# Two short attentions: tokens stored in three pieces, and the loads of later batches moved to GpSimd's queue

**Profiler page.** How to read it: one execution, slowest core, us unless ns; L and a number is a source line. 1 busy time by engine, 2 the same in 40 slices (tenths; PEclk the granted TensorE clock), 3 DMA queues, 4 the chain that set the end, 5 groups by cost and what they waited for, 6 DMA issues and landing times. The chain is left out here.

```text
span 4896.1 us, 77611 instructions
## 1 busy us (share of the span) xinstructions
PE 4044.6 (83%) x29323; PEld 2220.6 (45%) x29323; DVE 3492.3 (71%) x5389; ACT 2513.1 (51%) x3544; POOL 1396.9 (29%) x1033
## 2 busy tenths in 40 slices
PE   5659796999999999999968986848995768888883
PEld 3645334666656666666643333423443432222231
DVE  5469444899897777878764455757774658888868
ACT  2133242666666666666641233534663446777772
POOL 0000300677776666666657012000000100000000
PEclk5579897999999999999978997978996788999996
DMA  0024001111110000000013016325540433223300
GB/s 19 1 104 161 40 0 45 47 48 41 44 45 1 14 1 14 14 1 1 1 60 135 0 38 137 49 46 83 83 63 4 100 73 57 50 45 57 49 2 9
DMA packets 144610, 218.52 MB, mean 45 GB/s; under 512 B 20442, under 2 KB 109036, under 8 KB 143556
## 3 DMA queue, kind: packets, MB, share of 16 engines
q1 hardware_dynamic: 136548, 197.22, 17.4%
q0 software_dynamic: 6528, 16.42, 1.4%
q10 hardware_dynamic: 1184, 0.12, 0.0%
HBM read 154.00 MB, written 56.69 MB: 43 GB/s over the span
## 5 line engine op out<-in xcount | busy, mean ns | idle before, releaser
L3116 POOL TENSOR_TENSOR arena<-arena 128x512 f32<-128x512 f32 (+1 forms) x768 | 1149.5, 1498 | 528.2 <-ACT arena L3072 468.1
L2544 ACT ACTIVATE arena<-ps 128x1024 f32<-128x1024 f32 (+1 forms) x688 | 703.3, 1023 | 318.6 <-PE ps L2469 307.8
L3132 DVE TENSOR_TENSOR arena<-arena 128x1024 f32<-128x1024 f32 (+1 forms) x448 | 703.8, 1607 | 7.9 <-ACT arena L3099 5.9
L2562 DVE TENSOR_REDUCE arena<-ps 128x2 f32<-128x826 f32 (+1 forms) x576 | 564.8, 981 | 167.0 <-PE ps L2415 159.1
L3157 DVE TENSOR_TENSOR arena<-ps,arena 128x512 f32<-128x512 f32 (+1 forms) x768 | 527.8, 689 | 118.7 <-ACT arena L3066 87.5
L2415 PE MATMUL ps<-arena 48*128 48x413 bf16 (+3 forms) x1920 | 432.2, 331 | 132.4 <-DVE arena L2562 67.8
L3066 ACT ACTIVATE arena<-ps 128x1024 f32<-128x1024 f32 (+1 forms) x448 | 411.0, 960 | 214.6 <-PE ps L2993 214.6
L3072 ACT ACTIVATE arena<-arena 128x1024 f32<-128x1024 f32 (+1 forms) x448 | 429.6, 993 | 107.0 <-DVE arena L3132 104.2
L2993 PE MATMUL ps<-arena 64*128 64x256 f32 (+1 forms) x3328 | 425.2, 391 | 18.8 <-ACT arena L3094 12.4
L2488 PE MATMUL ps<-arena 128*9 128x256 f32 (+2 forms) x5504 | 430.9, 385 | 10.9 <-ACT arena L2532 8.0
L2974 PE MATMUL ps<-arena 128*128 128x256 f32 (+1 forms) x1664 | 419.6, 384 | 0.8 <-DVE arena L3140 0.8
(11 more groups left out here) (649 smaller groups left out, 5847.6 us busy)
## 6 DMA issues: line engine op xcount, KB each, us to landing
wide_keys<-arena SPq DMA_DIRECT2D x27, 800.5 KB, 3.5
arena<-wide_keys SPq DMA_DIRECT2D x27, 800.5 KB, 4.3
arena<-in_ctx_feat SPq DMA_DIRECT2D x12, 1601.0 KB, 10.6
arena<-ctx_parts SPq DMA_DIRECT2D x96, 200.1 KB
arena<-ctx_parts SPq DMA_DIRECT2D x192, 100.1 KB
arena<-in_ctx SPq DMA_DIRECT2D x16, 768.0 KB
arena<-diff_att_stack SPq DMA_DIRECT2D x60, 192.0 KB
ctx_parts<-arena SPq DMA_DIRECT2D x24, 400.2 KB, 3.8
```

The source lines that it names most:

```text
L2544: act.activation(self.prob[0:rows, u % 3, :], self.ps[0:rows, 2 * (u % 2):2 * (u % 2) + 2, :].rearrange("p n c -> p (n c)"), ACT.Exp).then ...
L2562: ins = dve.tensor_reduce(dst[:, :, j // 2], self.ps[:, 4:6, 0:hi - lo], AX.X, ALU.max)
L3116: pool.tensor_tensor(acc[0:rows, u % 2, :], before, sc[0:rows, u % 2, t, :], ALU.add).then_inc(added, 1)
L3132: dve.tensor_tensor(e, e, mb[0:rows, u % 2, None, :].to_broadcast([rows, n, 2 * S]), ALU.subtract).then_inc(sub_done, 1)
```

**Timings so far.**

- median of 3 runs: 4905.21 us
- profiled execution, and its span: 4897.87 us, 4896.1 us
- busy in the span: PE, DVE, ACT, POOL: 83%, 71%, 51%, 29%
- first attention: first projection, first look, first score: 2914.71, 2963.20, 2990.23 us
- first attention, 2930 to 2940 us: DMA share, GB/s: 0.99, 289
- first attention, 3060 to 3080 us: PE busy, granted clock: 17.65 of 20 us, 1.00
- second attention: first look: 3841.47 us

**Computes.**

```python
# layer 2 (two sets of queries and keys)
q0, q1, k0, k1, v = proj(wq0), proj(wq1), proj(wk0), proj(wk1), proj(wv)
s0 = einsum('bhqd,bhkd->bhqk', q0, k0) * scale - bias + causal
s1 = einsum('bhqd,bhkd->bhqk', q1, k1) * scale - bias + causal
diff_weights = softmax(s0) - lamb * softmax(s1)
heads = einsum('bhqk,bhkd->bhqd', diff_weights, v)
# layer 3 (one set)
q, k, v = split(x @ W_attn + b_attn, 3)
attn = softmax(where(causal, einsum('bhqd,bhkd->bhqk', q, k) / sqrt(8), MASK_VALUE))
out = einsum('bhqk,bhkd->bhqd', attn, v)
```

**Modification.** The tokens are projected, split and stored in three pieces, 0 to 256, 256 to 1024 and 1024 to 2048, and no longer in two of 1024. Batch 0 then waits for piece 0 alone, batches 1 to 3 for piece 1, batches 4 to 7 for piece 2. The loads of batches 1 to 7 go from the sync engine's queue to GpSimd's, each behind the landing of the batch before it; piece 2 is stored behind the loads of batch 2. The sync engine's queue keeps the high parts of pieces 0 and 1, batch 0's queries and the maximum rows.

```diff
-        self.jobs = [(c, r, side) for c in range(2) for r in range(sets) for side in range(2)]
+        self.pieces = ((0, S), (S, 2 * BANK), (2 * BANK, T))
+        self.jobs = [(c, r, side) for c in range(3) for r in range(sets) for side in range(2)]
...
         self.pool_fixed(pool, 0)
-        self.store_chunk(pool, 0, (1, 2), self.stored)
+        self.store_piece(pool, 0, (1, 2), self.stored)
         self.load_side(pool, 0, 1, s["keys_loaded"])
-        for r in range(1, self.ring):
+        self.pool_fixed(pool, 1)
+        self.store_piece(pool, 1, (1, 2), self.stored)
+        self.pool_load(pool, 1)
+        for r in range(2, self.ring):
             self.pool_fixed(pool, r)
-        self.store_chunk(pool, 1, (0, 1, 2), self.stored)
+        self.pool_load(pool, 2)
+        self.store_piece(pool, 2, (0, 1, 2), self.stored)
+        for b in range(3, B):
+            self.pool_load(pool, b)
...
     def load_side(self, eng, b, side, done):
-        if b % 4 == 0:
+        if b in (0, 1, 4):
             self.wait_stored(eng, b)
...
-    def sp_load(self, sp, b):
+    def pool_load(self, pool, b):
         s = self.sem
-        sp.wait_ge(s["stacks_loaded"], self.loads * 16 * b - self.loads * 8)
+        if b >= 2:
+            pool.wait_ge(s["stacks_loaded"], self.loads * 16 * (b - 1))
         if b >= self.ring:
-            sp.wait_ge(s["scored_b"], 2 * (b - self.ring + 1) * self.per_batch)
+            pool.wait_ge(s["scored_b"], 2 * (b - self.ring + 1) * self.per_batch)
         for side in range(2):
-            self.load_side(sp, b, side, s["stacks_loaded"])
+            self.load_side(pool, b, side, s["stacks_loaded"])
...
     def run_sp(self, sp):
-        self.store_chunk(sp, 0, (0,), self.stored_sp)
-        self.load_side(sp, 0, 0, self.sem["stacks_loaded"])
-        self.sp_load(sp, 1)
+        self.store_piece(sp, 0, (0,), self.stored_sp)
+        self.load_side(sp, 0, 0, self.sem["queries_loaded"])
+        self.store_piece(sp, 1, (0,), self.stored_sp)
         for p in range(self.pairs):
             self.sp_rows(sp, p)
-            b = p // self.per_batch + 2
-            if p % self.per_batch == 1 and b < B:
-                self.sp_load(sp, b)
```

More of the change, by code:

```diff
@@ L3722, in __init__ @@
         names = ("w_loaded", "masks_loaded", "masks_ready", "fixed_ready", "projected", "high_ready",
-                 "rest_ready", "mid_ready", "low_ready", "own_ready", "v_ready", "stacks_loaded", "keys_loaded", "looked_a", "looked_b",
+                 "rest_ready", "mid_ready", "low_ready", "own_ready", "v_ready", "stacks_loaded", "queries_loaded", "keys_loaded", "looked_a", "looked_b",
                  "free_a", "free_b", "half_look", "half_score", "split_ready", "turned_max", "rows_ready", "max_loaded",
@@ L3729, in __init__ @@
         self.stored = [st.sem(f"stored_{k}") for k in range(len(self.jobs))]
-        self.stored_sp = [st.sem(f"stored_sp_{k}") for k in range(2 * sets)]
+        self.stored_sp = [st.sem(f"stored_sp_{k}") for k in range(4 * sets)]
         dram = st.env.nc.dram_tensor
@@ L3792, in slots_of, with part_of, rest_of, got_of @@
         return ring_slot[:, 8 * x:8 * (x + 1), :]
-    def store_chunk(self, eng, c, parts, done):
+    def part_of(self, i, n):
+        c, r, side = self.jobs[i]
+        lo, hi = (x % (2 * BANK) for x in self.pieces[c])
+        return self.part[:, c // 2 * 2 * self.sets + 2 * r + side, n, lo:hi or 2 * BANK]
+    def rest_of(self, i):
+        lo, hi = self.pieces[self.jobs[i][0]]
+        return self.rest[:, i % 2, 0:hi - lo]
+    def got_of(self, i):
+        lo, hi = self.pieces[self.jobs[i][0]]
+        return self.ps[:, 2 * (i % 4):2 * (i % 4) + 2, :].rearrange("p n c -> p (n c)")[:, 0:hi - lo]
+    def store_piece(self, eng, c, parts, done):
         s = self.sem
-        cols = slice(c * 2 * BANK, (c + 1) * 2 * BANK)
-        for i, (chunk, r, side) in enumerate(self.jobs):
-            if chunk != c:
+        lo, hi = self.pieces[c]
+        cols = slice(lo, hi)
+        for i, (piece, r, side) in enumerate(self.jobs):
+            if piece != c:
                 continue
@@ L3806, in store_chunk @@
                     dst = self.stack[r][side][e, terms[0]:terms[-1] + 1:step, :, cols].rearrange("r x t -> x r t")
-                    src = self.part[64 * e:64 * (e + 1), i, n, None, :].to_broadcast([64, len(terms), 2 * BANK])
+                    src = self.part_of(i, n)[64 * e:64 * (e + 1), None, :].to_broadcast([64, len(terms), hi - lo])
                     eng.dma_start(dst, src).then_inc(done[i], 16)
@@ L3812, in wait_stored @@
         for i, job in enumerate(self.jobs):
-            if job[0] == b // 4:
-                if b == 0:
+            if job[0] == {0: 0, 1: 1, 4: 2}[b]:
+                if b < 4:
                     eng.wait_ge(self.stored_sp[i], 32)
@@ L3866, in pe_front @@
                 pe.wait_ge(s["rest_ready"], i - 3)
-            for n in range(2):
-                ins = pe.matmul(ps[:, 2 * (i % 4) + n, :], self.W(("wq", "wk")[side])[:, r * D:(r + 1) * D],
-                                x_feat[:, (2 * c + n) * BANK:(2 * c + n + 1) * BANK], start=True, stop=True)
+            lo, hi = self.pieces[c]
+            for n, col in enumerate(range(lo, hi, BANK)):
+                end = min(col + BANK, hi)
+                ins = pe.matmul(ps[:, 2 * (i % 4) + n, 0:end - col], self.W(("wq", "wk")[side])[:, r * D:(r + 1) * D],
+                                x_feat[:, col:end], start=True, stop=True)
             ins.then_inc(s["projected"], 1)
@@ L3882, in pe_look_a @@
         if m % (2 * self.per_batch) == 0:
-            pe.wait_ge(s["stacks_loaded"], self.loads * 16 * (b + 1) - self.loads * 8)
             if b == 0:
+                pe.wait_ge(s["queries_loaded"], self.loads * 8)
                 pe.wait_ge(s["keys_loaded"], self.loads * 8)
+            else:
+                pe.wait_ge(s["stacks_loaded"], self.loads * 16 * b)
             if b < self.ring:
@@ L4024, in act_front @@
     def act_front(self, act):
-        s, ps = self.sem, self.ps
-        jobs = self.jobs
+        s, jobs = self.sem, self.jobs
         def mid(i):
             act.wait_ge(s["rest_ready"], i + 1)
-            act.activation(self.part[:, i, 1, :], self.rest[:, i % 2, :], ACT.Copy).then_inc(s["mid_ready"], 1)
+            act.activation(self.part_of(i, 1), self.rest_of(i), ACT.Copy).then_inc(s["mid_ready"], 1)
         for i, (c, r, side) in enumerate(jobs):
             act.wait_ge(s["projected"], i + 1)
-            got = ps[:, 2 * (i % 4):2 * (i % 4) + 2, :].rearrange("p n c -> p (n c)")
             if self.bias:
-                ins = act.activation(self.part[:, i, 0, :], got, ACT.Identity, bias=self.W(("bq", "bk")[side]))
+                ins = act.activation(self.part_of(i, 0), self.got_of(i), ACT.Identity, bias=self.W(("bq", "bk")[side]))
             else:
-                ins = act.activation(self.part[:, i, 0, :], got, ACT.Copy)
+                ins = act.activation(self.part_of(i, 0), self.got_of(i), ACT.Copy)
             ins.then_inc(s["high_ready"], 1)
@@ L4079, in low @@
             dve.wait_ge(s["mid_ready"], i + 1)
-            dve.tensor_tensor(self.part[:, i, 2, :], self.rest[:, i % 2, :], self.part[:, i, 1, :], ALU.subtract
+            dve.tensor_tensor(self.part_of(i, 2), self.rest_of(i), self.part_of(i, 1), ALU.subtract
                               ).then_inc(s["low_ready"], 1)
@@ L4086, in dve_front @@
                 dve.wait_ge(s["low_ready"], i - 1)
-            got = ps[:, 2 * (i % 4):2 * (i % 4) + 2, :].rearrange("p n c -> p (n c)")
             scalar, op = (self.W(("bq", "bk")[side]), ALU.add) if self.bias else (1.0, ALU.mult)
-            dve.scalar_tensor_tensor(out=self.rest[:, i % 2, :], in0=got, scalar=scalar, in1=self.part[:, i, 0, :],
+            dve.scalar_tensor_tensor(out=self.rest_of(i), in0=self.got_of(i), scalar=scalar, in1=self.part_of(i, 0),
                                      op0=op, op1=ALU.subtract).then_inc(s["rest_ready"], 1)
```

**Effect.** New time over old: 0.9962, so close to no change.

The changed kernel took 4895.17 us (median of 20 runs) beside 4913.29 us for the kernel before (20 runs): ratio 0.9962, 95% interval 0.9952 to 0.9973. That is about 18.7 us faster (0.0038 x 4913.29), with 13 to 24 us inside the interval. One of the 20 runs of the changed kernel took 12843.92 us at a mean granted clock of 0.432, and the ratio leaves it out. The profiled execution took 4890.64 us, with a span of 4888.8 us.

What follows compares the result with a forecast made beforehand. TensorE was taken to idle on transfers in both attentions' openings and to set the pace later. Gains of 16 (first attention), 5 (second) and 2 (later rounds), 23 us of 4905, gave 4882 us, range 4867 to 4898.

Steps and rivals of the forecast that it cites:

- the class held likeliest: Whole kernel: a time within 0.5% of the kernel before, chance 0.48; faster by over 0.5% had 0.44, slower 0.08.
- The mechanism of the opening: Openings of both attentions: TensorE idles on transfers; smaller first stores and rows leaving when ready shorten its waits.
- The opening of the first attention: First attention: first score some 19 us earlier, less 3 us allowed for a late batch 1, leaving 16 us.
- The forecast first look: First attention, TensorE's first look at batch 0: about 9 us earlier through the smaller first stores.
- the wait for GpSimd's first stores: First attention: GpSimd's wait until the first stores land shrinks from 14.70 to about 5 us.
- the rows' landing: First attention, ahead of the first score: the first maximum rows land about 8 us after leaving, as before.
- Batch 1 being late: First attention: batch 1's loads must wait for piece 1 and GpSimd's issues; 3 us allowed as loss.
- The later rounds: Rounds after the openings: the sync queue without loads may take off 2 us of small waits.
- the way to the other side: GpSimd's queue brings batch 1 late and piece 2's stores hold up rows among scores: about 4912 us; slower had chance 0.08.
- The second attention: Second attention's opening: 5 us won from the smaller stores and the earlier batch 1; no load blocked the rows there.

**Why the prediction was right in the sum and wrong in its terms.**

The forecast was 4882 us against 4905.21, 23 us or 0.47% faster; measured were 0.38%, about 18.7 us, inside the range given and in the class held likeliest, within 0.5%. The mechanism of the opening was right; that the sum came so close is partly luck, as gains that were sized too small offset a loss that the sum left out. In what follows the first look is TensorE's first pass over products for their maxima, the first score the pass that needs these maxima as rows, and piece 2 the tokens 1024 to 2048.

**The main cause.** The first attention's opening no longer waits for the stores of 1024 tokens, nor do its first maximum rows wait behind batch 1's loads. Neither part does all of it alone. With three pieces but the loads on the sync engine's queue the kernel took 4909.72 us (ratio 1.0000); with the loads moved but two chunks, 4906.45 us (0.9980); with both, 0.9962. The split brings the first look forward by 11.1 us, in the run with the split alone by 12.3 us, and that time is only kept if the rows can follow it: with the split alone TensorE then stood 30.66 us at the first score. The move brings the first score another 13 us closer to the first look (51.44 - 37.37 = 14.1 us instead of 75.52 - 48.49 = 27.0).

**The opening of the first attention was under-sized.** Forecast was a first score 19 us earlier; it came 24.1 us earlier. The forecast first look, 9 us earlier, was 11.1. One term that was mis-sized was the wait for GpSimd's first stores: estimated as about 5 us, it measured 1.85. The other was the rows' landing, priced at the 8 us of before: ScalarE copied the first maxima to rows at 2961.62 us and could copy the next at 2967.62, so the first rows' trip took 6 us at most, issues included.

**Batch 1 being late did not happen.** The 3 us allowed for it in the first attention were not spent; no look waited for a transfer there. Batch 1's loads met the rows instead: beside them the third score waited 1.23 us.

**The later rounds were forecast with the wrong sign.** This is the step that failed. The sum had 2 us to win there, because the sync queue no longer carries loads. Instead the waits for maximum rows behind the first score rose from 0.29 to 8.35 us up to the 11th score, and TensorE's busy time on the way there from 36.12 to 41.44 us, at a granted clock of 0.74 instead of 0.85: 13.2 us of the 24.1 were given back. The larger part has its cause in piece 2's stores, which now pass among the scores. With these stores left out the kernel took 4871.8 us (ratio 0.9919), and the first attention ended 8.8 us earlier, some 7 us of it gained after the point where the stores had begun; with them moved behind batch 3's loads the waits of 1.93 and 5.19 us at the seventh and the ninth score were gone, and waits of up to 2.33 us came at the 11th to the 15th, behind the stores. The forecast named this mechanism, but only as the way to the other side, and its sum held nothing for it. Some 4.4 us of the 13.2 stay without the stores; the waits that are left fall beside the loads of batches 1 to 3 on GpSimd's queue, which no run isolated.

**The second attention.** Forecast 5 us, measured 7.0: the first score came 10.5 us earlier, 9.2 us of it with the first look, by the smaller first piece. The rows had not waited behind loads there before, but here too it took both parts: with the split alone that score came only 1.9 us earlier, with the move of the loads alone 1.1 us. By the end 3.5 us were given back, and as much returned when piece 2's stores were left out (3.5 us) or came later (3.4 us).

So 16 + 5 + 2 = 23 us stood for what was 24.1 + 10.5 gained and 12.9 + 3.5 given back (counted to the ends of the two attentions: 24.1 - 11.2 and 10.5 - 7.0): the gains were too small in the forecast and the loss was missing.

The queue of its own did not shield the rows from traffic. On this the Trainium skill's page "DMA: Bandwidth & Descriptors", section "Queues, rings and completion order", says that each DMA engine takes turns between the queues that have work for it, a packet at a time. The trace agrees that the engines are shared: from 2998 to 3010 us GpSimd's queue had 98.0% of the 16 engines' time and the sync engine's 0.5%, and the rows' trip, below 7.33 us when nothing else moves, took up to 13.86 us.

**What to carry to other kernels.**

When an opening wait is removed, ask what used to pass unnoticed in it: here 24 stores had been issued while TensorE still waited for its first score, and they now move beside small transfers on which every pair of rounds depends. A small transfer that is issued one at a time sets a pace of its own as soon as its trip is longer than the work between two of them, here a pair of rounds of 7.33 us; look for the copy or issue that waits for the one before it. Two changes can be worth more together than apart, when they remove two waits in a row (here ratios of 1.0000 and 0.9980 apart, 0.9962 together): a change that is worth nothing alone is not yet one to drop.

**What the runs showed that I had not expected.**

- Taking traffic off the queue that carries the rows did not make their trip independent of it: with the DMA engines full (share 0.99 to 1.02) the rows' copies came 9.6 and 13.9 us apart, against 7.33 us undisturbed, though the rows had the sync engine's queue to themselves.
- Issuing on the sync engine's queue was slowed by another queue's traffic: with the split alone, eight loads took it 16.89 us to issue while piece 2's stores were under way (DMA share 0.95), and the next eight 5.21 us. GpSimd was not slowed so: with the change its eight loads at 3003.95, beside piece 2's stores, took 5.20 us, and its eight at 2966.37, ahead of them, 5.04 us.
- Short waits can cost the clock: behind a wait of 5.19 us the changed kernel's two matmuls of 512 columns took 1.03 us together, against 0.60 at an earlier score, and the granted clock of the 10 us from 3010 on was 0.75; even with piece 2's stores left out, where none of the first eleven scores waited as long as 2 us, it fell back to 0.50 for about 3 us behind a wait of 1.95 us and again behind one of 1.71 us.
